# Test-time-memory scan: the sums over a chunk's own history read only the slots written so far

### What is the reference?

```python
def step(carry, xs):
    cp, cm = carry
    k_t, v_t, q_t, a_t, th_t, e_t = xs
    g = jax.vmap(jax.grad(loss_fn))(cp, k_t, v_t)
    s = lambda c: c[:, :, None]
    nm = jax.tree_util.tree_map(lambda m, gg: m * s(e_t) - s(th_t) * gg, cm, g)
    np_ = jax.tree_util.tree_map(lambda p, m: p * (1.0 - s(a_t)) + m, cp, nm)
    out_t = jax.vmap(_mlp, in_axes=(0, 0))(np_, q_t)
    new_carry = jax.lax.stop_gradient((np_, nm))
    return (new_carry, out_t)
...
_, ys = jax.lax.scan(step, (cur_p, cur_m), xs)
```

### Which lines change?

TensorE's loop of 16 turns becomes four loops of 4 turns, in which `n_max` is 4, 8, 12 and 16. The two sums over the chunk's own history read, and write in PSUM, only the first `n_max` slots of each batch: 32, 64, 96 or 128 columns. All other instructions of a step are the same, and they stand four times in TensorE's program where they stood once. The other engines' programs are not changed. The rest of the diff is indentation.

```diff
-                    with pe.Fori(0, NC) as i:
-                        t = c * NC + i
+                    for n_max in range(4, NC + 1, 4):
+                        with pe.Fori(n_max - 4, n_max) as i:
+                            t = c * NC + i
...
-                                mm = MM(hh(g), cols[:, b2, :], prod[:, g, 0, b2 * GW:(b2 + 1) * GW], start=b2 == 0, stop=b2 == 1)
+                                    mm = MM(part(hh(g), n_max), cols[:, b2, :], part(prod[:, g, 0, b2 * GW:(b2 + 1) * GW], n_max), start=b2 == 0, stop=b2 == 1)
...
-                                mm = MM(yy(g)[:, b2 * GW:(b2 + 1) * GW], rows_[:, b2, :], y_prod[:, g, :], start=True, stop=True)
+                                    mm = MM(part(yy(g)[:, b2 * GW:(b2 + 1) * GW], n_max), rows_[:, b2, :], part(y_prod[:, g, :], n_max), start=True, stop=True)
```

More of the change, by code:

```diff
@@ L1617, in _ @@
                         pe.wait_ge(split_ready, c + 1)
-                    with pe.Fori(0, NC) as i:
-                        t = c * NC + i
[L1621 to L1624, removed]
-                                for b2 in range(2):
-                                    for a in range(2):
[L1627 to L1640, removed]
-                                mm = MM(hh(g), cols[:, b2, :], prod[:, g, 0, b2 * GW:(b2 + 1) * GW], start=b2 == 0, stop=b2 == 1)
[L1642 to L1661, removed]
-                                mm = MM(yy(g)[:, b2 * GW:(b2 + 1) * GW], rows_[:, b2, :], y_prod[:, g, :], start=True, stop=True)
[L1663 to L1692, removed]
@@ new lines, in _, with forward_scores, forward_past, backward_scores @@
+                    for n_max in range(4, NC + 1, 4):
+                        with pe.Fori(n_max - 4, n_max) as i:
+                            t = c * NC + i
+                            def forward_scores(g):
+                                now = lambda a, b2, m: top(h_now[:, g, m, (2 * a + b2) * QB:(2 * a + b2 + 1) * QB])
+                                pe.wait_ge(parts_ready, 4 * t + g + 1)
+                                for cc in range(c if c >= APART else 0):
+                                    for b2 in range(2):
+                                        for a in range(2):
+                                            for w in range(3):
+                                                MM(score_h3(g)[:, 0:3 - w, cc, b2 * QB:(b2 + 1) * QB], h_f[:, cc, w, a, (2 * b2 + g) * GW:(2 * b2 + g + 1) * GW],
+                                                   top(h_now[:, g, 0:3 - w, (2 * a + b2) * QB:(2 * a + b2 + 1) * QB]), start=a + w == 0, stop=True, skip_group_check=True)
+                                for cc in range(c if c < APART else 0):
+                                    for b2 in range(2):
+                                        for n, (a, (w, m)) in enumerate((a, p) for a in range(2) for p in PAIRS):
+                                            MM(score_h(g)[:, cc, b2 * QB:(b2 + 1) * QB], h_f[:, cc, w, a, (2 * b2 + g) * GW:(2 * b2 + g + 1) * GW], now(a, b2, m),
+                                               start=n == 0, stop=n == 11)
+                                for n, (a, (w, m)) in enumerate((a, p) for a in range(2) for p in PAIRS):
+                                    mm = MM(first_y(g), b0_f[:, w, a, :, :].rearrange("p c m -> p (c m)"), top(h_now[:, g, m, 2 * a * QB:2 * (a + 1) * QB]), start=n == 0, stop=n == 11)
+                                mm.then_inc(scores_done, 1)
+                                pe.wait_ge(prod_ready, 2 * t + g + 1)
+                                for b2 in range(2):
+                                    mm = MM(part(hh(g), n_max), cols[:, b2, :], part(prod[:, g, 0, b2 * GW:(b2 + 1) * GW], n_max), start=b2 == 0, stop=b2 == 1)
+                                mm.then_inc(hh_done, 1)
+                            def forward_past(g):
+                                if c >= 1:
+                                    pe.wait_ge(coef_ready, 4 * (t - NC) + g + 1)
+                                    for n, (cc, (w, m)) in enumerate((cc, p) for cc in range(c) for p in PAIRS):
+                                        mm = MM(past_y(g), dy_t[:, cc, w, g, :], top(coef_y[:, g, m, cc, :]), start=n == 0, stop=n == 6 * c - 1)
+                                    mm.then_inc(past_y_done, 1)
+                            def backward_scores(g):
+                                pe.wait_ge(parts_ready, 4 * t + 2 + g + 1)
+                                for cc in range(c):
+                                    for n, (w, m) in enumerate(PAIRS):
+                                        MM(score_y(g)[:, cc, :], dy_f[:, cc, w, g * GW:(g + 1) * GW], top(dy_now[:, g, m, :]), start=n == 0, stop=n == 5)
+                                for a in range(2):
+                                    for n, (w, m) in enumerate(PAIRS):
+                                        mm = MM(first_h(g)[:, a * 2 * QB:(a + 1) * 2 * QB], b0_t[:, w, a * 128:(a + 1) * 128], top(dy_now[:, g, m, :]), start=n == 0, stop=n == 5)
+                                mm.then_inc(scores_done, 1)
+                                pe.wait_ge(yprod_ready, 2 * t + g + 3)
+                                for b2 in range(2):
+                                    mm = MM(part(yy(g)[:, b2 * GW:(b2 + 1) * GW], n_max), rows_[:, b2, :], part(y_prod[:, g, :], n_max), start=True, stop=True)
+                                mm.then_inc(yy_done, 1)
+                            def backward_past(g):
+                                if c >= 1:
+                                    pe.wait_ge(coef_ready, 4 * (t - NC) + 2 + g + 1)
+                                if c >= APART:
+                                    for a in range(2):
+                                        for b2 in range(2):
+                                            for cc in range(c):
+                                                for w in range(3):
+                                                    mm = MM(past_h3(g)[:, 2 * a + b2, 0:3 - w, :], h_t[:, cc, w, 2 * b2 + g, a * 128:(a + 1) * 128],
+                                                            top(coef_h[:, g, 0:3 - w, cc, b2 * QB:(b2 + 1) * QB]), start=cc + w == 0, stop=True, skip_group_check=True)
+                                    mm.then_inc(past_h_done, 1)
+                                elif c >= 1:
+                                    for a in range(2):
+                                        for b2 in range(2):
+                                            o = (2 * a + b2) * QB
+                                            for n, (cc, (w, m)) in enumerate((cc, p) for cc in range(c) for p in PAIRS):
+                                                mm = MM(past_h(g)[:, o:o + QB], h_t[:, cc, w, 2 * b2 + g, a * 128:(a + 1) * 128], top(coef_h[:, g, m, cc, b2 * QB:(b2 + 1) * QB]),
+                                                        start=n == 0, stop=n == 6 * c - 1)
+                                    mm.then_inc(past_h_done, 1)
+                            forward_scores(0)
+                            forward_past(0)
+                            forward_scores(1)
+                            backward_scores(0)
+                            forward_past(1)
+                            backward_past(0)
+                            backward_scores(1)
+                            backward_past(1)
```

### Where does the old version spend its time?

One profiled execution on the slowest core, in us unless ns is written; L12 is line 12 of the kernel. 1 busy time (PEld: TensorE's weight loads), 2 busy tenths in 40 slices (PEclk: granted clock), 3 DMA queues, 4 the chain that ended last, 5 costly groups with the idle time before them and its releaser, 6 DMA issues. The chain is left out here.

```text
span 4448.7 us, 109537 instructions
## 1 busy us (share of the span) xinstructions
PE 3744.6 (84%) x44268; PEld 3132.7 (70%) x44268; DVE 2504.3 (56%) x8138; ACT 549.9 (12%) x1173; POOL 740.6 (17%) x1900
## 2 busy tenths in 40 slices
PE   6999999999999999697656566687998878859587
PEld 5898988769989887454424455687997778857444
DVE  4454545145455452223756888888787887852413
ACT  0101011310010112211211110101001000001011
POOL 1000000000000000000002434334343332332021
PEclk9999999999999999777855555555555555556589
DMA  1010000000000000100003110111000000021111
GB/s 37 16 17 2 16 2 16 2 6 16 2 16 16 2 1 2 25 0 4 0 10 91 32 35 29 31 29 31 26 25 32 22 29 24 22 75 46 21 39 27
DMA packets 189736, 96.97 MB, mean 22 GB/s; under 512 B 139463, under 2 KB 172535, under 8 KB 188632
## 3 DMA queue, kind: packets, MB, share of 16 engines
q1 hardware_dynamic: 183574, 84.19, 8.1%
q10 hardware_dynamic: 4626, 7.39, 0.4%
q0 software_dynamic: 1280, 2.10, 0.2%
HBM read 76.11 MB, written 15.96 MB: 21 GB/s over the span
## 5 line engine op out<-in xcount | busy, mean ns | idle before, releaser
L349 PEld LDWEIGHTS im_acc<-im_cwt,im_chan 128*128 128x128 f32 x2048 | 268.7, 191 | 123.0 <-issue 117.3
L468 ACT ACTIVATE im_a<-im_acc 128x512 f32<-128x512 f32 x256 | 152.9, 597 | 1376.7 <-PE im_acc L349 1376.7
L204 POOL DMA_DIRECT2D image_rows<-im_ho x16 | 9.6, 603 | 1761.2 <-DVEq L459 1761.2
L445 DVE COPY im_chan<-im_ring 128x512 f32<-128x512 f32 x192 | 132.8, 692 | 286.8 <-PE im_ring L296 286.8
L346 PE MATMUL im_acc<-im_u,im_e 97*128 97x512 f32 x512 | 265.3, 599 | 7.6 <-DVE im_u L439 7.6
L349 PE MATMUL im_acc<-im_cwt,im_chan 128*128 x2048 | 270.1, 274 | 0.0
L258 PE MATMUL im_ring<-im_d,im_a 128*128 128x128 f32 (+1 forms) x2048 | 242.5, 281 | 19.1 <-issue 12.9
L258 PEld LDWEIGHTS im_ring<-im_d,im_a 128*128 128x128 f32 x2048 | 239.5, 198 | 22.1 <-issue 18.5
L1641 PE MATMUL sc_ps<-H,sc_cols 128*128 128x128 f32 x768 | 231.2, 457 | 11.9 <-POOL H L1528 11.5
L439 DVE COPY im_u<-im_ring 80x512 f32<-80x512 f32 x256 | 171.6, 685 | 118.8 <-PE im_ring L290 118.8
L406 DVE COPY im_half_t<-im_ring 128x480 f32<-128x480 f32 x192 | 168.5, 903 | 116.5 <-PE im_ring L258 116.5
(11 more groups left out here) (394 smaller groups left out, 7460.3 us busy)
## 6 DMA issues: line engine op xcount, KB each, us to landing
sc_g_row<-mem_g_rows_dram SPq DMA_DIRECT2D x96, 256.0 KB, 3.5
im_wbd<-in_c_mix_dram SPq DMA_DIRECT2D x32, 400.0 KB, 6.1
sc_w_row<-mem_w_rows_dram SPq DMA_DIRECT2D x192, 64.0 KB, 2.5
sw_g_all<-sw_gates SPq DMA_DIRECT2D x8, 768.0 KB
mem_hist_h_dram<-sc_hist_h ACTq DMA_DIRECT2D x6, 512.0 KB, 3.0
mem_hist_dz_dram<-sc_hist_dz ACTq DMA_DIRECT2D x6, 512.0 KB, 3.7
mo_hist_dz<-mem_hist_dz_dram SPq DMA_DIRECT2D x8, 384.0 KB, 6.4
mo_hist_h<-mem_hist_h_dram SPq DMA_DIRECT2D x8, 384.0 KB, 6.5
```

Source lines behind the costliest of these rows:

```text
L349: mm = MM(acc[:, p % 2, m:512:4], chan[:, p % 2, m * 128:(m + 1) * 128], cwt[:, bass.ds(l, 1), :].rearrange("p a c -> p (a c)"), start=Fal ...
L468: nc.scalar.activation(a[:, g, :, :].rearrange("p c (w x) -> p (c w) x", x=32)[:, :, p * 4:p * 4 + 4], acc[:, p % 2, :].rearrange("p (c m) ...
```

### What were the times without the change?

| what | value |
|---|---|
| time, median of 3 runs | 4446.72 us (4445.55 to 4456.87) |
| span of the profiled execution | 4448.7 us |
| PE (TensorE matmul) busy | 3744.6 us, 84% |
| PEld (TensorE weight load) busy | 3132.7 us, 70% |
| DVE (VectorE) busy | 2504.3 us, 56% |
| POOL (GpSimd) busy | 740.6 us, 17% |
| scan, first to last of its matmuls | 2403 to 3968 us |
| granted TensorE clock, 3115 to 3370 us | 0.51 |

### What was expected?

VectorE was taken to carry the scan's chain of steps, its 70 us of waits on TensorE bounding most of the gain. Some 20 us saved in all, from 4446.7 us, gave 4427 us, range 4408 to 4447.

### Faster or slower?

The edit hardly moved the run time (-0.36%).

The changed kernel takes 4433.9 us (median of 5 runs, 4432.6 to 4439.4) against 4447.7 us (5 runs, 4445.6 to 4456.9) for the kernel before: a ratio of 0.9964, 95% interval 0.9949 to 0.9979, or 9 to 23 us less. Its profiled execution spans 4430.4 us, where the kernel before took 4448.7.

What follows compares the result with a forecast made beforehand.

Steps and rivals of the forecast that it cites:

- a cut of 0.45, 0.45, 0.25 and 0 us per sum: TensorE's two sums in the scan: estimated savings by quarter of a chunk, 1.15 us per step on average, 110 us of TensorE time.
- its danger: Float32 weight loads in the scan's sums: if they set the pace, the cut is nothing; no separate chance given.
- half of the proportional cut: By columns alone the four loops would keep 25, 50, 75 and 100% of a sum's 0.99 us; less was taken.
- Which sums lie on the path: Early step: `hh` of group 1 precedes VectorE's 0.24 us wait, `yy` the 0.56 us one; two cuts would take both.
- What a larger cut would have given: Two cuts of 0.45 us save about 0.8 us in an early step of the last chunk; scan, some 20 us.
- Where in the scan it acts: 6 us in the last chunk, some more in the fourth, less in third and fifth; little in steps 8 to 11.
- The counted danger of the loops: Each of 18 added loop entries might hold TensorE 1.2 us, making the time 4468 us; no separate chance given.

### Why was the prediction right, and which of its terms was not?

The time of 4433.9 us lies within the forecast range of 4408 to 4447 us, 7 us above the 4427 us named as likeliest, and the change is faster as forecast. But the scan gave 8.3 us where some 20 were forecast, and about as much again came from outside the scan, which the forecast did not count.

**The main cause of the measured gain in the scan: a sum of 32 columns holds TensorE 0.14 us less (0.99 to 0.85 us), because three of the four gaps in it stay at 213 ns, the time of a float32 weight load of 128 columns, however few columns stream.** The forecast took a cut of 0.45, 0.45, 0.25 and 0 us per sum in the four quarters of a chunk; measured, from the sum's first matmul to the next line's start, it was 0.14, 0.11, 0.05 and 0. This term of the forecast's sum was three to five times too large. Each float32 sum stands as four pairs of load and matmul. With 128 columns the second matmul starts 353 ns behind the first, with 32 columns 213; every later one starts 213 ns behind the one before in both, and so do the loads. By the first gap a column streams in 1.66 ns, 128 of them in about 213 ns: in the kernel before, load and streaming took equally long, so that a cut of the columns alone left the load's time. The forecast had named this as its danger ("if the float32 loads set the pace, the cut is nothing") and yet took half of the proportional cut, since a part of the 232 ns of busy time per load might be waiting; the loads in fact follow each other by 213 ns. That the floor is the load's and not the matmul's own was shown by loads of 64 instead of 128 weight columns, still in float32: two matmuls then start 7 ns apart and the next two 0.13 us later, and a sum of 32 columns holds TensorE for 0.36 us. How much of that is the narrower load, and how much that the two matmuls write different halves of the partitions, no run separates.

On loads the Trainium skill ("TensorE: Matmul & The Clock Gate", section "LDWEIGHTS (loading the stationary operand)") says that their time goes by the number of columns and not by the contraction rows. The trace agrees in direction, with 0.13 us from one side-by-side pair to the next at 64 weight columns against 0.21 us from one matmul to the next at 128. The Trainium skill's formula gives 107 ns for 128 columns, an estimate by that page, which is half of the 213 ns measured for float32. The Trainium skill (same page, section "Weight-path perf modes — Fast Weight Load (FWL) and DoubleRow") says that the fast load is on for 128 weights of a type other than float32; with bf16 loads of the same size the matmuls of a sum start 66 ns apart.

**Which sums lie on the path was right.** The forecast read from one early step that the `hh` sum of group 1 delays the scores VectorE waits for and the `yy` sum of group 0 the product it waits for next. With bf16 operands in these two alone the scan's steps fell from 1556.1 to 1531.9 us; with all four sums in bf16 they took 1532.7 us. The other two sums add nothing.

**What a larger cut would have given was right too.** The forecast was 0.8 us for an early step of the last chunk and 20 us for the scan. With bf16 operands and all columns, where a sum holds TensorE for 0.17 us instead of 0.99, such a step fell by 0.95 us (17.25 to 16.30) and the scan's steps by 23.4 us. With the change's own small cut the same step fell by 0.32 us, a little more than two cuts of 0.14.

**Where in the scan it acts was right.** The forecast put most of the gain in the last and the fourth of the six chunks, less in the third and fifth, and none in the first two. Measured were nothing in the first two chunks, 1.5, 2.5, 2.0 and 2.4 us in the third to sixth, and nothing in the last four steps of a chunk, which still read all columns.

**The counted danger of the loops was nothing.** The forecast reckoned with up to 1.2 us for each of 18 added loop entries. It took that price from TensorE's idle time at the head of a chunk, which is a wait for VectorE's last result of the chunk before and no cost of a loop. Four loops per chunk with all columns read left the scan's steps at 1556.0 us and the time at a ratio of 1.0007 (0.9991 to 1.0023).

**About half of the measured difference lies outside the scan, and why stays open.** Two timings of the changed kernel, in separate sets of runs, gave 0.9964 and 0.9962, about 16 us, of which the scan explains 8. Two profiles of the changed kernel show the output stage behind the scan at 171.5 and 167.6 us, two of the kernel before at 176.8 and 172.7 us, with the same instructions at average granted clocks of 0.63 and 0.64 against 0.60 and 0.62. Taking all kernels measured, the six profiles with fewer columns have it at 167.4 to 171.5 us, and from the scan's last step to the end 477.0 to 486.2 us; the six with all columns at 172.5 to 176.8 and 486.4 to 496.1 us. A shorter scan is not what does it: with bf16 operands and all columns the scan was 23 us shorter, and the output stage took 176.8 and 172.5 us. Nor is the longer TensorE program, which with all columns left it at 176.8 us. That the stage's start decides it was tried by making the scan's last store wait for a copy: with the start put back by 1.9 us in the kernel before, the stage took 177.7 us, yet the whole was faster, 0.9979 (0.9968 to 0.9991). With it put back by 1.2 us in the changed kernel, the stage took 176.5 us, yet the gain stayed, 0.9965 (0.9952 to 0.9979). So the time behind the scan goes with the granted clock there, and what in the change raises that clock these runs do not settle. The forecast came within 7 us of the measured time by luck, because this part made up for the cut that was too small; by the scan alone the time would have been about 4439 us, 12 us above the likeliest and still in a range that reached to 4447.

### What carries over to other kernels?

Before you cut the columns of small float32 matmuls, set the time between the starts of two weight loads beside what the columns take to stream: here both were 213 ns at 128 columns, so three quarters of the columns were worth 0.14 of a sum's 0.99 us. Cut the load instead, by loading only as many weight columns as the output needs partitions (64 instead of 128, with which the matmuls ran two by two: 0.9935 of the time of the kernel before, in float32), and do it first for those matmuls behind which another engine waits. Where the stages behind run with a clock that changes, read the gain of a stage from its own instructions, and don't credit it with the whole difference of two medians.

### What was not expected of the hardware?

- The busy time of the matmuls fell from 231.2 to 215.6 us while 37.5% of the columns went, and that of the loads stood still at 178 us. The Trainium skill ("Perfetto Trace Analysis", section "Identifying the Most-Contended Engine") says that matmul busy time is no good measure of how close TensorE is to its peak, and names load busy time among the measures to take instead; here the load time, 178.2 and 178.0 us, was the one that showed how little had changed.
- A DMA issued from ScalarE's program did not wait for the computation ahead of it: with a 1.91 us copy put ahead of a store, the copy began at 3967.70 us and the store was issued at 3967.71. Only a semaphore held it (copy at 3961.16 us, issue at 3963.09).
- The scan's 96 steps repeat to 0.1 us in total between two profiles of one kernel (1556.1 and 1556.1 us), while the image stage ahead differed by 9 us (1810.3 and 1801.3) and the output stage behind by 4 us (176.8 and 172.7).
